# Causal attention on 64-partition halves: score products and masks in pairs, a list-scheduled order, and rows copied inside SBUF

## The chip, the cores and the metric

One Trainium2 chip, 8 cores, each running the same program; a core differs from the others only in the 256 tokens that it finishes in the last layers. The causal attention, which is changed here, is computed in full by every core. The metric is the device time of the slowest core in microseconds (us), median of the runs. The profile is one execution on the slowest core.

## The reference

Eight layers on x of 2048 tokens by 128 features; one of them, the fifth, is the causal attention (B = 1 here after reshaping to T = 2048, 16 heads of 8 features):

```python
x_proj = x @ Wqkv + bqkv
q = x_proj[:, :, :C].reshape(B, n_head, T, hd)
k = x_proj[:, :, C:2 * C].reshape(B, n_head, T, hd)
v = x_proj[:, :, 2 * C:].reshape(B, n_head, T, hd)
att = jnp.einsum('bhtd,bhsd->bhts', q, k) * (1.0 / jnp.sqrt(jnp.float32(hd)))
att = jnp.where(causal, att, jnp.float32(-jnp.inf))
att = jax.nn.softmax(att, axis=-1)
y = att @ v
```

The layers around it (linear attention, two feed-forward layers, a delta rule, two mixtures of experts, a bilinear attention) are not changed.

## The kernel before

`program` runs the layers as stages, one after the other, with a barrier of all engines between stages. `causal_attention` (L800) normalises x, then its stage `cap` prepares the rows: PE forms q, k and v for 16 tiles of 128 tokens, DVE adds the bias (L914), PE turns them so that features lie on partitions, ACT copies them (`flat`), and q and k are each split into three bf16 parts, high, middle and low (`parts`; ACT L897, DVE L922, L924, L926). SP writes every part to the DRAM tensor `ca_rows` (L843), in the six pairings of parts of q and k whose products are summed: 6 x 8 = 48 rows for each head. Pool fills `qs`, `ks` and other tiles (L856 and after).

`quads` (L932) works on four heads at a time. A quad's rows are loaded from `ca_rows` into `qs` and `ks` (L988, L989), where `ks` holds two heads on the two halves of the partitions and `qs` has a tile of its own for each head, zero on the other half, so that a product over all 128 partitions takes one head alone. A block is 512 queries (c = 3, 2, 1, 0) of a quad, 16 blocks in all. For each block:

- maxima: 128 queries x up to 512 keys of scores (PE L1020, on the diagonal with a mask product L1023), reduced by DVE (L1134); 640 in all, through three PSUM banks.
- turn and spread: the negated maxima are turned by PE (L1066), split into three bf16 rows by DVE (L1147 to L1151), and brought by SP through DRAM under the rows of q (L996, L999), so that the next product subtracts them.
- weights: 128 keys x up to 512 queries (PE L1038, mask L1041), exponentials by ACT (L1114); 640 in all, through three banks, and six once the maxima are over. Four heads of one tile of 128 keys are a cell; there are 160 cells, 64 of them on the diagonal.
- values: four products of 32 columns each (L1055) side by side in f32 for one cell; ACT copies the sums (L1103), PE turns them (L1076) and DVE divides (L1157, L1158).

The order of PE's queue is written by a rule: `due[n]` says how many maxima are issued by cell n, with 72 ahead of the first cell and then 4.3 for each cell; ACT and DVE follow in the same order. `project` multiplies with Wproj.

## Time and profile before

| | us |
|---|---|
| median of 3 runs (1634.55 to 1679.07) | 1635.35 |
| the profiled execution's own time | 1617.76 |
| its span, core 4 (all cores 1606.7 to 1616.0) | 1616.0 |
| PE busy (its share of the span) | 1345.7 (83%) |
| DVE busy | 1018.5 (63%) |
| ACT busy | 611.2 (38%) |

The causal attention takes some 550 us of the span. Busy times are shares over stages with different limits, so they are to be read phase by phase. Granted clock 1.00 is 2.4 GHz, 0.50 is 1.2 GHz. A product's row has its start and its duration; the pace of a stream of products is the distance of their starts.

### The profile page before, as it was taken

What the parts mean: (1) busy time and instruction counts of PE and PEld (TensorE: products, weight loads), DVE (VectorE), ACT (ScalarE), POOL (GpSimd) and SP (SyncE); (2) the same over time, 40 slices, a digit from 0 to 9 for tenths busy, and PEclk for the clock granted to TensorE, in tenths of its full rate; (3) what the DMA queues carried; (4) which work ended last, traced back from release to release, by engine and by line L of the source; (5) the groups of instructions that cost most, each with busy time, mean ns of one, the idle gap of its engine ahead of it and who ended that gap; (6) DMA issues with size and microseconds to landing.
All of it is one profiled execution on the core that took longest, in us unless ns stands there. A gap on an engine that the chain in (4) does not pass through costs nothing. (4 is left out here: it accounts for less than half of the span.)

```text
span 1616.0 us, 27923 instructions; the slowest of 8 cores (1606.7 to 1616.0 us)
## 1 busy us (share of the span) xinstructions
PE 1345.7 (83%) x11086; PEld 729.2 (45%) x11086; DVE 1018.5 (63%) x2107; ACT 611.2 (38%) x1180; POOL 399.9 (25%) x305
## 2 busy tenths in 40 slices
PE   3775468999968636999999999995995998999984
PEld 1232257888855311334333334344672443444433
DVE  3998456767643748888888888417736755444413
ACT  2010331000014311666666666874751023444332
POOL 2666224221010800000000000000003632776760
PEclk8998577999958758999999999996997999999996
DMA  4000100000000151002002000003001100000001
GB/s 120 0 0 0 28 15 2 4 3 3 3 1 4 58 152 32 10 2 42 2 2 42 3 1 2 2 1 108 1 1 31 40 9 1 1 1 1 1 1 40
DMA packets 16425, 31.28 MB, mean 19 GB/s; under 512 B 5508, under 2 KB 9732, under 8 KB 15772
## 3 DMA queue, kind: packets, MB, share of 16 engines
q1 hardware_dynamic: 16296, 29.50, 6.7%
q8 instruction: 88, 1.44, 0.4%
q14 instruction: 41, 0.34, 0.1%
HBM read 22.67 MB, written 6.62 MB: 18 GB/s over the span
## 5 line engine op out<-in xcount | busy, mean ns | idle before, releaser
L1134 DVE TENSOR_REDUCE caq_most<-caq_s 128x1 f32<-128x512 f32 (+3 forms) x640 | 347.4, 604 | 81.6 <-PE caq_s L1020 47.3
L1114 ACT ACTIVATE caq_pt<-caq_s 128x512 f32<-128x512 f32 (+3 forms) x640 | 296.2, 541 | 189.1 <-PE caq_s L1038 131.6
L1020 PE MATMUL caq_s<-ca_ks,ca_qs 128*128 128x512 bf16 (+3 forms) x640 | 226.0, 360 | 41.4 <-DMA ca_ks<-ca_rows 23.1
L1038 PE MATMUL caq_s<-ca_qs,ca_ks 128*128 128x512 bf16 (+3 forms) x640 | 213.0, 352 | 6.4 <-DMA ca_qs<-ca_row 5.9
L1055 PE MATMUL caq_pv<-caq_pt,ca_vh 128*32 128x512 f32 (+3 forms) x1280 | 150.0, 541 | 2.0 <-ACT caq_os L1103 2.0
L1995 DVE TENSOR_REDUCE bas_most<-bas_s 128x2 f32<-128x1024 f32 x64 | 77.8, 1222 | 87.3 <-PE bas_s L1868 87.2
L1038 PEld LDWEIGHTS caq_s<-ca_qs,ca_ks 128*128 128x128 bf16 x640 | 61.5, 98 | 143.1 <-ACT caq_pt L1114 94.6
L1020 PEld LDWEIGHTS caq_s<-ca_ks,ca_qs 128*128 128x128 bf16 x640 | 62.6, 98 | 113.3 <-DVE caq_most L1134 67.6
L1964 ACT ACTIVATE ahead_room<-bas_s 128x1024 f32<-128x1024 f32 x64 | 65.5, 1024 | 126.2 <-PE bas_s L1885 125.5
L1882 PE MATMUL bas_s<-ba_qT,ba_kT 64*128 64x256 f32 x512 | 89.8, 428 | 1.6 <-ACT ahead_room L1964 0.8
L1986 POOL TENSOR_TENSOR ahead_room<-ahead_room 128x512 f32<-128x512 f32 x56 | 71.0, 1268 | 51.6 <-ACT ahead_room L1964 51.6
L1124 POOL COPY ca_vh<-ca_vall 128x512 f32<-128x512 f32 x4 | 2.4, 615 | 308.4 <-PE caq_pv L1055 291.1
L1988 POOL TENSOR_TENSOR ahead_room<-ahead_room 128x512 f32<-128x512 f32 x56 | 70.9, 1265 | 4.4
L1897 PE MATMUL bas_pv<-ahead_room,ba_v 128*64 128x256 f32 x512 | 69.3, 392 | 0.1
L456 POOL TENSOR_TENSOR la_sq<-la_st,la_phi 128x512 f32<-128x512 f32 x36 | 55.2, 1540 | 42.3 <-DVE la_st L386 42.3
L275 PE MATMUL la_acc<-la_sq,la_pick 128*128 128x512 f32 x72 | 42.9, 692 | 22.6 <-POOL la_sq L456 22.5
L186 POOL TENSOR_TENSOR m1ln_rstd<-m1ln_ve,mhalf 128x8 f32<-128x8 f32 x2 | 3.3, 1670 | 221.5 <-DVE m1ln_ve L129 221.5
L1023 PE MATMUL caq_s<-ca_later,identb 128*128 128x128 bf16 x256 | 57.0, 223 | 0.0
L1882 PEld LDWEIGHTS bas_s<-ba_qT,ba_kT 64*128 64x128 f32 x512 | 38.6, 184 | 39.8 <-ACT ahead_room L1964 21.7
L1563 ACT ACTIVATE dr_out<-drr_outs 128x128 f32<-128x128 f32 x16 | 4.4, 278 | 136.7 <-PE drr_outs L1525 136.7
L1477 PE MATMUL drr_bank<-drr_AT,drr_ma 64*64 64x64 f32 x1280 | 55.3, 219 | 0.1
L1041 PE MATMUL caq_s<-ca_earlier,identb 128*128 128x128 bf16 x256 | 54.0, 219 | 0.0
(396 smaller groups left out, 2504.2 us busy)
## 6 DMA issues: line engine op xcount, KB each, us to landing
ca_rows<-ca_parts SPq DMA_DIRECT2D x12, 512.0 KB
ca_qs<-ca_rows SPq DMA_DIRECT2D x16, 192.0 KB
ca_ks<-ca_rows SPq DMA_DIRECT2D x16, 192.0 KB
bak_w<-in_ba_w SPq DMA_DIRECT2D x8, 320.0 KB, 2.8
m_up<-in_moe_up SPq DMA_DIRECT2D x2, 640.0 KB
m_down<-in_moe_down SPq DMA_DIRECT2D x2, 640.0 KB, 7.7
la_cos<-in_la_cos SPq DMA_DIRECT2D x1, 1024.0 KB
la_sin<-in_la_sin SPq DMA_DIRECT2D x1, 1024.0 KB
```

Source lines behind the costliest of these rows:

```text
L1020: mm = nc.tensor.matmul(s1[m % RING][:, 0:width], qs[q % 2][:, h, i * P:(i + 1) * P], ks[q % 2][:, h // 2, k * CH:k * CH + width], start=T ...
L1023: mm = nc.tensor.matmul(s1[m % RING][:, width - P:width], identb[:, :], later[:, :], start=False, stop=True)
L1038: mm = nc.tensor.matmul(bank(j)[:, lo:CH], ks[q % 2][:, h // 2, k * P:(k + 1) * P], qs[q % 2][:, h, c * CH + lo:(c + 1) * CH], start=True, ...
L1055: mm = nc.tensor.matmul(pv[h * VW:(h + 1) * VW, lo:CH], vh[q % 2][:, k, h, :], pt[n % SLOTS][:, h, lo:CH], start=k == 0, stop=n == last_ce ...
L1114: nc.scalar.activation(pt[n % SLOTS][:, h, lo:CH], bank(j)[:, lo:CH], ACT.Exp, scale=scale).then_inc(S("exp"), 1)
L1134: nc.vector.tensor_reduce(most[b % 2][:, h, i, k:k + 1], s1[m % RING][:, 0:width], AX.X, ALU.max).then_inc(S("max"), 1)
L1882: nc.tensor.matmul(s2[:, h, k, :], kT[head(h), p, (KT * m + k) * P:(KT * m + k + 1) * P], qT[head(h), p, :], start=True, stop=False)
L1897: mm = nc.tensor.matmul(pv[p % 2][head(h), 0:OWN], v[:, KT * m + k, p, head(h)], pt[n % SLOTS][:, h, k, :], start=m == 0 and k == 0, stop= ...
L1964: nc.scalar.activation(pt[n % SLOTS][:, :, :, :].rearrange("p h k q -> p (h k q)"), s2[:, :, :, :].rearrange("p h k q -> p (h k q)"), ACT.Exp,
L1986: pool.tensor_tensor(total, total, item[:, :, 0, :], ALU.add).then_inc(S("first"), 1)
L1988: pool.tensor_tensor(total, total, item[:, :, 1, :], ALU.add).then_inc(S("acc"), 1)
L1995: nc.vector.tensor_reduce(most[p % 2][:, t, c, :], scores(j), AX.X, ALU.max).then_inc(S("most"), 1)
```

## The change

- The DRAM tensor `ca_rows` goes. `stack` copies rows from `parts` to `qs` and `ks` inside SBUF, 24 copies for a quad, each with 8, 16 or 24 rows of one head. In `cap` those of the first quad are issued as the parts become ready.
- `qs` holds two heads on its two halves, as `ks` does. Score products take 48 (maxima) or 51 (weights) rows of one half. Pool no longer fills `qs` and `ks`.
- A mask is added for two heads of a pair together by four products of 64 partitions and 64 columns, with `pick` and `block_mask`, which are put together from 12 small loads and some fills.
- The order of maxima, weights, values, turns and finishes comes from `work_order`, a list scheduler with costs of its own; PE, ACT and DVE follow its list.
- Maxima, turns and finishes share a ring of four banks (`freed`); weights have three throughout; `pt` has four slots, where it had three.

```diff
-        qs = [S.sb(f"qs{s}", [P, HEADS, T], BF16) for s in range(2)]
+        qs = [S.sb(f"qs{s}", [P, 2, T], BF16) for s in range(2)]
         ks = [S.sb(f"ks{s}", [P, 2, T], BF16) for s in range(2)]
-        onesb, zerosb = S.sb("onesb", [3, 2 * T], BF16), S.sb("zerosb", [3, T], BF16)
+        onesb = S.sb("onesb", [3, 2 * T], BF16)
...
+        def stack(sp, q, s, g, landed):
+            n, at = PARTS - g, (0, 3 * D, 5 * D)[g]
+            for h in range(HEADS):
+                own = slice(D * (HEADS * q + h), D * (HEADS * q + h + 1))
+                src = parts[own, 0, g, :].unsqueeze(1).to_broadcast([D, n, T]) if s == 0 else parts[own, 1, 0:n, :]
+                at_head = P // 2 * (h % 2) + at
+                sp.dma_start((qs, ks)[s][q % 2][at_head:at_head + n * D, h // 2, :], src).then_inc(landed, 16)
...
                 def _(sp):
-                    for part, s in ((0, 0), (1, 0), (0, 1), (2, 0), (1, 1), (2, 1)):
...
+                    sp.wait_ge(R("ones"), 1)
...
-                    sp.wait_ge(R("rows"), 16 * 16)
+                    sp.wait_ge(R("blank"), 2)
+                    for at in (0, H):
+                        sp.dma_start(pickf[at + 1:at + H, 0, 0:H - 1], W["ident"][0:H - 1, 0:H - 1]).then_inc(R("pieces"), 16)
...
+                    for s, g, name in ((0, 0, "high"), (0, 1, "middle"), (1, 2, "high"), (0, 2, "low"), (1, 1, "middle"), (1, 0, "low")):
+                        sp.wait_ge(R(name), s + 1)
+                        stack(sp, 0, s, g, R("rows"))
+                    sp.wait_ge(R("rows"), 16 * (4 + 2 * PARTS * HEADS))
                 @block.gpsimd
                 def _(pool):
+                    pool.memset(onesb[:, :], 1.0).then_inc(R("ones"), 1)
+                    pool.memset(pickf[:, :, :], 0.0).then_inc(R("blank"), 1)
+                    pool.memset(blockf[:, :, :], -1e30).then_inc(R("blank"), 1)
...
+                    dve.wait_ge(R("pieces"), 16 * 12)
+                    dve.wait_ge(R("whole"), 4)
+                    nc.vector.tensor_copy(pick[:, :, :], pickf[:, :, :]).then_inc(R("mask"), 1)
+                    nc.vector.tensor_copy(block_mask[:, :, :], blockf[:, :, :]).then_inc(R("mask"), 1)
...
+def work_order(blocks, cells, items, rings, slots):
+    HEADS, R = 4, 0.10
+    LATENCY, SWITCH, CHAIN, MASK, SHORT = 0.20, 0.15, 4.2, 0.11, 0.7
+    NEVER = 1e9
+    columns = lambda k, c: CH - max(0, k - TC * c) * P
+    last_item = {b: m for m, (b, i, k, h) in enumerate(items)}
+    first_cell, last_cell = {}, {}
+    for n, (b, k) in enumerate(cells):
+        first_cell.setdefault(b, n)
+        last_cell[b] = n
+    order, mode, partner = [], "rows", None
+    tile, issue, act, dve = [0.0, 0.0], 0.0, 0.0, 0.0
+    exp_end, freed, negated, shifted, copied = [], [], {}, {}, {}
+    values_end = []
+    to_turn, to_finish = [], []
+    m = 0
+    def start(kind, half):
+        t = max(issue + 0.027, tile[half]) if half is not None else max(tile)
+        return t if mode == kind else max(issue, max(tile)) + SWITCH
+    ring_free = lambda: freed[len(freed) - rings[1]] + R if len(freed) >= rings[1] else 0.0
+    while len(values_end) < len(cells) or to_finish:
+        j, v = len(exp_end), len(values_end)
+        choices = []
+        if j < HEADS * len(cells):
+            n, h = divmod(j, HEADS)
+            ready = exp_end[j - rings[0]] + R if j >= rings[0] else 0.0
+            if h == 0 and n == first_cell[cells[n][0]]:
+                ready = max(ready, shifted.get(cells[n][0], NEVER))
+            if n - slots < v and ready < NEVER:
+                t = max(start("rows", h % 2), ready)
+                choices.append((t + 0.05 * max(0.0, min(act - t, 2.0)), act, t, "weights"))
+        if m < len(items):
+            t = max(start("rows", items[m][3] % 2), ring_free())
+            choices.append((t + 0.05 * max(0.0, min(dve - t, 2.0)), dve, t, "maxima"))
+        if v < len(cells) and HEADS * v + HEADS <= j:
+            b = cells[v][0]
+            ready = exp_end[HEADS * v + HEADS - 1] + R
+            if v == first_cell[b] and b:
+                ready = max(ready, copied.get(b - 1, NEVER) + R)
+            if ready < NEVER and not (to_finish and v == last_cell[b]):
+                t = max(start("columns", None), ready)
+                hungry = (j < HEADS * len(cells) and act - t < SHORT) or (m < len(items) and dve - t < SHORT)
+                choices.append((t + (1.2 if hungry and j // HEADS - v < slots - 1 else 0.0), 0.0, t, "values"))
+        if to_turn:
+            t = max(start("turn", None), negated[to_turn[0]] + R, ring_free())
+            choices.append((t, -5.0, t, "turn"))
+        if to_finish:
+            t = max(start("turn", None), copied[to_finish[0]] + R, ring_free())
+            choices.append((t - 1.0 if issue > copied[to_finish[0]] else t + 0.3, 0.0, t, "finish"))
+        t, what = min(x for x in choices if partner in (None, x[3]))[2:]
+        issue, partner = t, None
+        if what == "weights":
+            b, k = cells[n]
+            width, diagonal = columns(k, blocks[b][1]), k >= TC * blocks[b][1]
+            mode, tile[h % 2] = "rows", t + width / 2400 + (MASK if diagonal else 0.0)
+            act = max(act, tile[h % 2] + LATENCY) + 0.012 + 0.000985 * width
+            exp_end.append(act)
+            order.append((what, j))
+            partner = what if diagonal and h % 2 == 0 else None
+        elif what == "maxima":
+            b, i, k, h = items[m]
+            c = blocks[b][1]
+            width = min(CH, (TC * c + i + 1) * P - k * CH)
+            mode, tile[h % 2] = "rows", t + width / 2400 + (MASK if k == c else 0.0)
+            dve = max(dve, tile[h % 2] + LATENCY) + 0.06 + 0.00106 * width
+            freed.append(dve)
+            if m == last_item[b]:
+                dve += 0.23
+                negated[b] = dve
+                to_turn.append(b)
+            order.append((what, m))
+            partner = what if k == c and h % 2 == 0 else None
+            m += 1
+        elif what == "values":
+            b, k = cells[v]
+            mode, end = "columns", t + columns(k, blocks[b][1]) / 600 + 0.02
+            tile = [end, end]
+            values_end.append(end + LATENCY)
+            if v == last_cell[b]:
+                act = max(act, end + LATENCY) + 0.53
+                copied[b] = act
+                to_finish.append(b)
+            order.append((what, v))
+        elif what == "turn":
+            b = to_turn.pop(0)
+            mode, tile = "turn", [t + 0.12, t + 0.12]
+            dve = max(dve, t + 0.37) + 0.27
+            freed.append(dve)
+            dve += 1.0
+            shifted[b] = dve + CHAIN
+            order.append((what, b))
+        else:
+            b = to_finish.pop(0)
+            mode, tile = "turn", [t + 0.45, t + 0.45]
+            dve = max(dve, t + 0.7) + 0.5
+            freed.append(dve)
+            order.append((what, b))
+    return order
...
+    SLOTS, WRING, MRING = 4, 3, 4
+    order = work_order(blocks, cells, items, (WRING, MRING), SLOTS)
+    use = {step: n for n, step in enumerate(step for step in order if step[0] in ("maxima", "turn", "finish"))}
...
+                def stack_quad(q):
+                    for s in range(2):
+                        for g in range(PARTS):
+                            stack(sp, q, s, g, S(f"stack{q % 2}"))
...
                     if b == 0:
-                        stack(1)
-                    if c == order[q][0] and 0 < q < QUADS - 1:
+                        stack_quad(1)
+                    if c == NC - 1 and 0 < q < QUADS - 1:
                         sp.wait_ge(S("weights"), HEADS * (last_cell[NC * q - 1] + 1))
-                        stack(q + 1)
+                        stack_quad(q + 1)
...
+                    if m == first_item[b] and c == NC - 1 and q:
+                        pe.wait_ge(S(f"stack{q % 2}"), 16 * 2 * PARTS * HEADS * ((q + 1) // 2))
+                    if use["maxima", m] >= MRING:
+                        pe.wait_ge(S("freed"), use["maxima", m] - MRING + 1)
                     width = min(CH, (i + 1) * P - k * CH)
-                    last = k == c
-                    mm = nc.tensor.matmul(s1[m % RING][:, 0:width], qs[q % 2][:, h, i * P:(i + 1) * P],
-                                          ks[q % 2][:, h // 2, k * CH:k * CH + width], start=True, stop=not last)
-                    if last:
-                        mm = nc.tensor.matmul(s1[m % RING][:, width - P:width], identb[:, :], later[:, :], start=False, stop=True)
-                    mm.then_inc(S("maxima"), 1)
-                def weights(n, h):
+                    mm = nc.tensor.matmul(ring(("maxima", m))[:, 0:width], qs[q % 2][rows(h, ROWS), h // 2, i * P:(i + 1) * P],
+                                          ks[q % 2][rows(h, ROWS), h // 2, k * CH:k * CH + width], start=True, stop=k != c)
+                    if k != c:
+                        mm.then_inc(S("maxima"), 1)
+                    elif h % 2:
+                        for half in range(2):
+                            for x in (m - 1, m):
+                                at = width - P + HALF * half
+                                mm = nc.tensor.matmul(ring(("maxima", x))[:, at:at + HALF], pick[rows(items[x][3], HALF), half, :],
+                                                      block_mask[rows(items[x][3], HALF), 0, :], start=False, stop=half == 1)
+                                if half:
+                                    mm.then_inc(S("maxima"), 1)
...
+                    pe.wait_ge(S("freed"), use["turn", b] - MRING + 1)
+                    nc.tensor.transpose(ring(("turn", b))[0:HEADS * TC, 0:P], negm[b % 2][:, :], ident[:, :]).then_inc(S("turned"), 1)
...
+                for what, x in order:
+                    if what == "maxima":
+                        maxima(x)
+                    elif what == "weights":
+                        weights(x)
+                    elif what == "values":
+                        values(x)
+                    elif what == "turn":
+                        turn(x)
+                    else:
+                        finish(x)
```

The masks of the weights follow the same pattern with `pick` 2 and 3. The DVE instructions keep their shapes.

## Rows read from the trace of the kernel before

**Rows 1.** Windows by phase: length, busy us (count) of five engines, clock, DMA, GB/s

```profile
571.50:593.60 22.10, 0.00 (x0) 0.00 (x0) 0.00 (x0) 1.28 (x1) 1.17 (x2) 0.50 0.73 189
593.60:640.10 46.50, 31.91 (x89) 7.49 (x89) 41.66 (x78) 0.00 (x0) 0.00 (x0) 0.76 0.01 2
640.10:1028.40 388.30, 377.58 (x2650) 147.91 (x2654) 329.89 (x675) 256.06 (x543) 1.23 (x2) 1.00 0.07 14
1028.40:1083.00 54.60, 50.84 (x418) 18.21 (x417) 4.34 (x15) 47.23 (x114) 0.00 (x0) 1.00 0.01 2
```

**Rows 2.** Waits from 640 to 1028 us, DVE and PE: total, times, longest

```profile
DVE caq_most L1134 <- PE caq_s L1023: 29.3, 38, 4.7
DVE caq_most L1134 <- PE caq_s L1020: 24.4, 51, 1.7
...
PE caq_s L1020 <- DVE caq_most L1134: 8.3, 26, 1.1
```

**Rows 3.** Timeline of one full cell: start, us, engine, line, operation

```profile
759.64 2.48 DVE L1134 TENSOR_REDUCE caq_most<-caq_s 128x1 f32<-128x512 f32 x4 [0.33 <-PE caq_s L1020]
...
760.82 1.06 PE L1055 MATMUL caq_pv<-caq_pt,ca_vh 128*32 128x512 f32 x8
...
761.82 0.39 PE L1038 MATMUL caq_s<-ca_qs,ca_ks 128*128 128x512 bf16 x1
...
762.26 0.38 PE L1038 MATMUL caq_s<-ca_qs,ca_ks 128*128 128x512 bf16 x1
...
763.65 0.64 PE L1055 MATMUL caq_pv<-caq_pt,ca_vh 128*32 128x512 f32 x4
```

**Rows 4.** Timeline at the first chain, and a diagonal cell's mask

```profile
633.76 0.42 PE L1066 MATMUL caq_misc<-ident,caq_negm 128*16 128x128 f32 x1
...
640.12 0.61 PE L1038 MATMUL caq_s<-ca_qs,ca_ks 128*128 128x512 bf16 x1 [5.94 <-DMA ca_qs<-ca_row]
...
675.54 0.22 PE L1041 MATMUL caq_s<-ca_earlier,identb 128*128 128x128 bf16 x1
...
675.60 0.27 PE L1020 MATMUL caq_s<-ca_ks,ca_qs 128*128 128x256 bf16 x1
```

**Rows 5.** Timeline of PE in the bilinear attention

```profile
1350.73 0.39 PE L1868 MATMUL bas_s<-bas_kb,bas_qb 64*128 64x512 bf16 x2 [0.20 <-DVE bas_most L1995]
1351.05 0.60 PE L1921 MATMUL bas_yT<-bas_kb,bas_onesb 128*128 128x512 bf16 x2
```

**Rows 6.** Timeline of the preparation

```profile
535.08 6.92 POOL L856 MEMSET ca_qs<- 128x8192 bf16 x1 [4.55 <-POOLq L40]
...
535.12 6.97 DVE L910 CAST ca_later<-ca_maskf 128x128 bf16<-128x128 f32 x1 [1.95 <-PEq L40]
535.12 5.46 PE L870 MATMUL cap_proj<-ca_wqkv,UT 128*128 128x384 f32 x8 [1.43 <-PEq L40]
...
542.67 8.01 PE L870 MATMUL cap_proj<-ca_wqkv,UT 128*128 128x384 f32 x24 [2.09 <-DVE cap_xq L914]
...
560.01 3.08 DVE L924 CAST ca_parts<-ca_y 128x2048 bf16<-128x2048 f32 x1
...
567.86 1.23 DVE L924 CAST ca_parts<-ca_y 128x2048 bf16<-128x2048 f32 x1
...
569.12 2.29 DVE L926 TENSOR_TENSOR ca_parts<-ca_y,ca_parts 128x2048 bf16<-128x2048 f32 x1
...
593.69 2.60 PE L1020 MATMUL caq_s<-ca_ks,ca_qs 128*128 128x512 bf16 x5 [23.14 <-DMA ca_ks<-ca_rows]
```

**Rows 7.** An issue of SP, and the window in which rows come in

```profile
639.41 0.42 SPq L989 DMA_DIRECT2D ca_ks<-ca_rows  x1
...
640.00:645.00 5.00, 4.88 (x24) 2.36 (x28) 2.48 (x7) 4.07 (x8) 0.00 (x0) 0.65 1.02 197
```

**Rows 8.** Windows of PE's clock, columns as in rows 1

```profile
250.00:255.00 5.00, 3.88 (x16) 3.08 (x16) 3.47 (x6) 2.19 (x4) 0.00 (x0) 0.50 0.00 0
...
613.00:616.00 3.00, 1.96 (x6) 0.48 (x5) 3.00 (x6) 0.00 (x0) 0.00 (x0) 1.00 0.00 0
```

217 lines of the change are left out of this document (83 added, 134 removed).

## Prediction

> **What bounds the kernel now.** I first read the windows that cut the causal attention into its phases [rows 1]: after the preparation of the rows (535 to 571.5 us) a stretch in which no compute engine works (571.5 to 593.6), row maxima alone (593.6 to 640.1), maxima, weights and values together (640.1 to 1028.4), and a tail without maxima (1028.4 to 1083.0). Nothing outside 535 to 1083 us is touched. In the long phase PE is busy 377.6 of 388.3 us at full clock, DVE 329.9, ACT 256.1. So PE is the bound there, and the waits say the same: DVE waits 53.7 us for score products, in 89 places, while PE waits for DVE only 8.3 us [rows 2]; ACT is idle a third of the phase. One cell of full width shows how [rows 3]: from the start of one set of value products (760.82) to the next (763.65) pass 2.83 us. Of it 1.00 us is values, the rest eight score products that start 0.22 us apart, and 0.1 us. DVE works 2.48 us of it, on four reductions. The tail is paced by PE and ACT together, and the empty stretch before 593.6 by DMA: the first product waited 23.1 us for it [rows 6].
>
> **Preparation: DRAM is left out.** Today the rows go out to DRAM and come back; the third part of k is ready at 569.12 + 2.29 = 571.4 us, the first product starts at 593.7 [rows 6]. Two things change.
> First, DVE's two casts of the masks stand first in its queue and take 6.9 us each while Pool fills `ca_qs` [rows 6], the very length of that fill. They go, and so do the fills of `qs` and `ks`. The casts hold the bias additions up to 542.1, and PE, whose ring of four banks is full after four products (eight rows, 5.46 us at the lower clock), stands behind them. Without the casts PE goes on at 540.6; the twelve products left took 8.0 us after the casts [rows 6], so all is over some 8.5 us after 540.6 instead of 542.7, and I count 2.3 us. Another cast, L924, takes 3.08 us where its second instance takes 1.23, again beside a Pool fill: 1.9 us more. The last part is ready at about 567.2, 4.2 us earlier. The added wait of DVE for 12 small loads stands ahead of the splits: SP issues them behind a Pool fill half as long as that of `ca_qs` (3.5 us) and four copies of ones, 16 issues of 0.42 us or, with more rows, about 1, so they land between 547 and 556. The first high part is due near 555 (560.01 less a subtraction of 2.3 and the 2.3 gained). I cost it at 0; if it lands 3 us late, all splits are 3 us late. The new product masks need no further wait.
> Second, after the last part only four copies of 96 KB remain. Issue is 0.42 us each [rows 7], 1.7 us; 384 KB at the 197 GB/s that rows coming into these tiles show [rows 7] take 2.0 us, and landing some 2 us; the stage change about 1.2. The first product starts at 567.2 + 6.9, near 574, that is **19.5 us** earlier. No row shows a copy from SBUF to SBUF. Bounds: at twice the 197 GB/s it gains 1 us more; at a quarter of 197 GB/s the 1.5 MB from 555 on take 31 us and only 5 us are gained. I take the middle since source and target are those of nearby rows.
> Here the Trainium skill bears on it, in DMA: Bandwidth & Descriptors, section Why a DMA increments its semaphore by 16 and not by 1: a transfer is spread over the largest number of engines, at most 16, that divides the slowest dimension of both sides. The new sources have 8 partitions, so by it 8 engines carry them, and at half the rate the last 384 KB take 2 us longer: 17.5 instead of 19.5. No row of before shows it, and the sum stands without it.
>
> **Scores on halves.** 640 score products for maxima and 640 for weights stay, each now on 64 of the 128 rows of the array. Two that stand beside each other on different halves can run together. The bilinear attention shows it: two 64x128 products of 512 columns lie within 0.39 us, and the next 128x128 product starts 0.32 us after the first, the change of tiling included [rows 5]. Two products on the whole array take 0.44 [rows 3]. `work_order` gives a fixed list, which I wrote out for its order alone; none of its times is used. Of the neighbours in it that are both score products, 953 stand on different halves and 193 on the same, so pairing mostly holds. A full cell costs PE 1.00 (values) + 4 pairs x 0.215 + 0.2 for changes of tiling = 2.06 us, against 2.83 now and 2.48 for DVE. PE is no longer the bound; DVE's reductions are next.
> Masks: today one product of 128 columns each, 0.06 us from start to start [rows 4], two for a pair of heads, 0.12. The change makes it four of 64 columns. Lower bound: half the columns, on two halves at once, 0.06 a pair; upper bound: each as long as a whole one today, 0.24. I take 0.14, near the row: 256 pairs x 0.02, 5 us of PE time, all hidden under PE's slack of 0.4 us a cell. At the upper bound 31 us of PE, of which half shows in diagonal cells.
>
> **The order, the four banks, the last tile.** The listing has 81 maxima before the first weights (72 now), then maxima and weights about one for one. The chain that turns a block's maxima into rows in `qs` (PE 633.76, weights start 640.12) leaves PE without work for 5.9 us [rows 4], and DVE has 4.8 us without work in that phase [rows 1]; with maxima issued into that gap I count **3.5 us** gained. The turn and finish now share the maxima's banks; their DVE work is the same.
> Long phase: DVE's 329.9 us stay. Upper bound of the time: the present 388 us; lower bound 333, DVE never waiting. With four banks (2.5 us of reductions, against 1.0 us of values in between) and a PE with slack I take DVE busy at 95%: 347 us, **41 us** gained.
> Tail: the listing leaves 90 exponentials behind the last maxima, today 108. ACT had 47.2 us for 114 instructions in that phase [rows 1], 0.414 each; 94 take 39 us, gaps and the last finish 4: 43 instead of 54.6, **11.5 us** gained.
> SP gets 24 issues for each quad where it had 8 or 12, 10 us at 0.42; they stand behind the same waits as now, and the next block's rows are due 20 us or more later. Hidden; if not, a block's weights start up to 6 us late, three times.
>
> **Sum.** 19.5 + 3.5 + 41 + 11.5 = 75.5 us off the profiled execution's 1617.8, 1542. The median of the runs lies 17.6 us above that execution, so 1635.35 - 75.5 = **1560**.
>
> **Rivals.** Chance of the forecast, 1545 to 1585: 0.62.
> 1. Better: DVE at 99% in the long phase (14 us more) with copies at twice the rate (1), and up to 8 us more where chains of later blocks hide too: 1537 to 1545. Chance 0.08.
> 2. Slow copies: all as forecast, but only 5 us gained in the preparation and two quads late: 1575 to 1590. Chance 0.07. For it: no row shows such a copy.
> 3. The order does not feed DVE better. PE is in order; a weights product that waits for its bank holds up the maxima behind it, and DVE's 53.7 us of waits stay. Gain 19.5 + 3.5 + 11.5: 1601. For it: DVE waits in 89 places today. Against: PE has no slack today to catch up. Chance 0.13.
> 4. The change does not do what it says: the halves do not run together here. Then PE keeps 2.83 us a cell, 5 to 30 us of masks come on top, and only the preparation and the chain gain: 23 us less up to 15 of masks that show: 1612 to 1627. Against it: the pairs of [rows 5]. Chance 0.05.
> 5. Slower than before: PE's clock. A thinner stream of products could leave the clock at its lower level, 1.2 GHz, in the long phase. From 250 to 255 us it stays at 0.50 while PE is busy 3.88 of 5 us; from 613 to 616 it is 1.00 while PE is busy 1.96 of 3 [rows 8]. The forecast has PE busy about 80%. At 0.50 all that is array time doubles: a full cell about 3.9 us; a diagonal one has 5/8 of the columns, 2.5 with its masks. 96 x 3.9 + 64 x 2.5 are 534 us, with the 46 us ahead, less PE's 17 of maxima in it, 563 instead of 489.4 (593.6 to 1083.0), less 19.5: 54 us slower, 1689. It decides from 75.5 / (75.5 + 54) = 0.58 of the time at the lower clock. Against it: at that clock PE would be without gaps, and after 640.1, in dense work, the clock is back at 1.00 over the phase. Chance 0.05.
> The Trainium skill's TensorE: Matmul & The Clock Gate (What's actually happening) makes the throttled clock the default which activity releases; by that rule this rival is the one to fear, with the price just worked out.
>
> **Numbers.** The range 1535 to 1600 takes in cases 1, 2 and half of 3. About 2% (33 us) is what a measurement of this kernel can tell from no change; the line is at 1602.6. Faster: forecast, 1, 2 and over half of 3, 0.85. Within 2%: the rest of 3 and 4, 0.10. Slower by over 2%: 0.05.
>
> **What would show it.** First score product at 571 to 577 us; no time over 1.5 us for the mask casts; in the long phase DVE busy above 92%, PE below 90% and its granted clock 1.00; two 64x128 products within 0.4 us; last maximum near 965, end of the division near 1008. Wrong if score products of both halves start 0.2 us apart, if the copies take over 8 us after the last split, if DVE still waits 50 us for products, or if the clock falls at the start of each block.

## The result: faster by 2.2%, under half of the forecast gain

| | before | after |
|---|---|---|
| median of the runs | 1634.96 us | 1598.72 us (1592.46 to 1601.66) |
| ratio, with 95% interval | 1 | 0.978 (0.975 to 0.980) |
| first score product | 589.5 | 574.0 |
| head: first product to first weights | 46.8 | 44.7 |
| long phase: to the last maximum | 388.3 | 366.2 (357.0 to 372.8) |
| tail: to the end of the last division | 54.5 | 59.7 (59.7 to 61.3) |

The last four rows are medians over the eight cores of the profiled execution. The gain is 36 us where 75.5 were forecast; the phases give 15.5 + 2.1 + 22.1 - 5.2 = 34.5 of it. All later phase times are such medians; the windows shown are of one core each. Ratios and intervals compare only executions in which no die ran slower than the other at a lower clock.

The windows of the slowest core (7), in the columns of [rows 1], answer to those: preparation, last copies, head, long phase, tail.

```profile
535.00:567.00 32.00, 22.44 (x94) 15.50 (x92) 20.55 (x23) 17.20 (x18) 5.42 (x11) 0.75 0.21 39
567.00:575.30 8.30, 0.00 (x0) 0.03 (x1) 0.00 (x0) 0.00 (x0) 0.01 (x1) 0.50 0.35 73
575.30:620.00 44.70, 40.16 (x124) 9.53 (x125) 43.78 (x85) 1.28 (x1) 1.15 (x2) 0.50 0.00 1
620.00:988.00 368.00, 340.04 (x3152) 121.76 (x3151) 321.47 (x670) 262.09 (x564) 1.23 (x2) 0.95 0.07 15
988.00:1048.00 60.00, 48.93 (x392) 15.43 (x391) 4.22 (x15) 41.20 (x93) 0.00 (x0) 0.91 0.01 1
```

The stretch without a compute engine shrank from 22.1 us to 9.6 (ScalarE's last copy ends at 565.64, PE starts at 575.30). In the long phase PE is still busy 340 of 368 us; the change from [rows 1] that matters is the column of the clock, 0.95 and 0.91 where it was 1.00. (Clocks in the text are shares of 2.4 GHz.) The same two phases on core 5, which runs the same list:

```profile
624.40:981.40 357.00, 328.80 (x3151) 119.93 (x3150) 321.31 (x669) 261.85 (x564) 1.23 (x2) 0.98 0.08 16
981.40:1041.10 59.70, 49.07 (x396) 15.51 (x392) 4.36 (x16) 41.34 (x93) 0.00 (x0) 0.91 0.01 1
```

Core 5's phase is 11 us shorter. Its clock is still at the head's 0.50 for the first 11.2 us, then holds at 1.00 until it falls once near the end:

```profile
624.40:635.60 11.20, 11.20 (x57) 2.97 (x60) 8.36 (x16) 6.84 (x14) 0.00 (x0) 0.50 0.40 77
635.60:973.50 337.90, 310.12 (x3032) 114.43 (x3024) 307.08 (x640) 251.23 (x543) 1.23 (x2) 1.00 0.07 14
```

One fall on core 7, in windows of 2 us:

```profile
788.00:790.00 2.00, 1.45 (x16) 0.63 (x15) 2.00 (x5) 1.88 (x5) 0.00 (x0) 1.00 0.00 0
790.00:792.00 2.00, 1.59 (x29) 0.99 (x29) 2.00 (x6) 1.88 (x5) 0.00 (x0) 1.00 0.00 0
792.00:794.00 2.00, 2.00 (x13) 0.56 (x16) 1.14 (x3) 0.87 (x2) 0.00 (x0) 0.52 0.00 0
794.00:796.00 2.00, 2.00 (x16) 0.24 (x8) 0.00 (x0) 0.09 (x1) 0.00 (x0) 0.62 0.00 0
796.00:798.00 2.00, 1.26 (x22) 0.80 (x21) 1.85 (x3) 1.68 (x6) 0.00 (x0) 1.00 0.00 0
```

In the timeline there, first on core 7, then the same group of products on core 5:

```profile
791.97 3.57 PE L1172 MATMUL caq_pv<-caq_pt,ca_vh 128*32 128x512 f32 x16
...
795.91 1.45 ACT L1209 ACTIVATE caq_pt<-caq_s 128x256 f32<-128x256 f32 x4 [3.04 <-PE caq_s L1156]
796.08 1.46 DVE L1238 TENSOR_REDUCE caq_most<-caq_s 128x1 f32<-128x512 f32 x2 [2.93 <-PE caq_s L1125]
```

```profile
794.63 1.92 PE L1172 MATMUL caq_pv<-caq_pt,ca_vh 128*32 128x512 f32 x16
```

With PE busy 70 to 80% the clock fell, just ahead of two cells' value products. They took 3.57 us instead of 1.92, and DVE and ACT, both busy in full before, stood idle about 3 us. This is what a fall costs: its half speed matters because dense work follows the thin stretch.

The waits of the long phase on core 7, as in [rows 2]: DVE now waits 39.7 us in 42 places instead of 53.7 in 89, fewer and longer.

```profile
DVE caq_most L1238 <- PE caq_s L1125: 24.4, 27, 3.6
DVE caq_most L1238 <- PE caq_s L1133: 15.3, 15, 2.2
```

The preparation, against [rows 6] and [rows 7]:

```profile
546.94 0.43 DVE L932 CAST ca_pick<-cap_pickf 128x512 bf16<-128x512 f32 x1 [1.38 <-DMA cap_blockf<-in_ca_mask]
...
552.06 7.42 SPq L831 DMA_DIRECT2D ca_qs<-ca_parts  x8
...
560.38 1.23 DVE L941 CAST ca_parts<-ca_y 128x2048 bf16<-128x2048 f32 x1
561.64 2.29 DVE L943 TENSOR_TENSOR ca_parts<-ca_y,ca_parts 128x2048 bf16<-128x2048 f32 x1
...
564.90 6.36 SPq L831 DMA_DIRECT2D ca_ks<-ca_parts  x8
...
575.30 1.04 PE L1125 MATMUL caq_s<-ca_ks,ca_qs 48*128 48x512 bf16 x4 [10.30 <-PEq L40]
```

And the tail's PE and ACT, from the trace's timeline: two cells and a change of block.

```profile
1001.13 1.06 PE L1172 MATMUL caq_pv<-caq_pt,ca_vh 128*32 128x512 f32 x8
...
1003.21 0.39 PE L1148 MATMUL caq_s<-ca_qs,ca_ks 51*128 51x512 bf16 x1 [0.47 <-ACT caq_pt L1209]
...
1003.70 1.06 PE L1172 MATMUL caq_pv<-caq_pt,ca_vh 128*32 128x512 f32 x8
...
1010.36 3.08 PE L1172 MATMUL caq_pv<-caq_pt,ca_vh 128*32 128x512 f32 x16
```

```profile
1014.07 1.57 ACT L1209 ACTIVATE caq_pt<-caq_s 128x512 f32<-128x512 f32 x3 [3.18 <-PE caq_s L1148]
...
1018.20 2.07 ACT L1209 ACTIVATE caq_pt<-caq_s 128x512 f32<-128x512 f32 x4 [0.59 <-PE caq_s L1148]
```

A cell lasts 1003.70 - 1001.13 = 2.57 us where ACT needs 2.07 for its four exponentials: PE waits for one of three banks (0.47 us), then ACT for PE. Before, the weights had six banks once the maxima were over. The ring is not the tail's whole loss. With all rows and the same ring of three (a3 below) a full cell takes 2.56 us too, but the tail is 52.8 us: there the clock never falls, and over the diagonal cells of a block the value groups start 5.65 us apart, here 6.67, both at the full clock. First core 5 here, then core 5 of a3:

```profile
997.23 1.06 PE L1172 MATMUL caq_pv<-caq_pt,ca_vh 128*32 128x512 f32 x8
1003.90 0.85 PE L1172 MATMUL caq_pv<-caq_pt,ca_vh 128*32 128x512 f32 x4
```

```profile
1020.31 1.07 PE L1150 MATMUL caq_pv<-caq_pt,ca_vh 128*32 128x512 f32 x8
1025.96 0.64 PE L1150 MATMUL caq_pv<-caq_pt,ca_vh 128*32 128x512 f32 x4
```

### The profile page after: what moved, and what is told of

It is laid out like the page before. It is cut to its first block and busy times, and to the rows that moved or that the text cites. A ratio compares the mean times of both kernels' runs of the same rounds, so it can differ in the third digit from the quotient of the medians.

```text
span 1590.7 us, 29004 instructions; the slowest of 8 cores (1573.8 to 1590.7 us)
## 1 busy us (share of the span) xinstructions
PE 1324.1 (83%) x11598; PEld 705.3 (44%) x11598; DVE 1004.2 (63%) x2107; ACT 610.7 (38%) x1180; POOL 376.8 (24%) x306
## 5 line engine op out<-in xcount | busy, mean ns | idle before, releaser
L1238 DVE TENSOR_REDUCE caq_most<-caq_s 128x1 f32<-128x512 f32 (+3 forms) x640 | 340.5, 603 | 53.4 <-PE caq_s L1125 36.3
L1125 PE MATMUL caq_s<-ca_ks,ca_qs 48*128 48x512 bf16 (+3 forms) x640 | 182.9, 380 | 21.4 <-PEq L40 10.3
L1148 PE MATMUL caq_s<-ca_qs,ca_ks 51*128 51x512 bf16 (+3 forms) x640 | 176.6, 359 | 28.1 <-ACT caq_pt L1209 26.0
L1172 PE MATMUL caq_pv<-caq_pt,ca_vh 128*32 128x512 f32 (+3 forms) x1280 | 159.9, 596 | 0.6
L1148 PEld LDWEIGHTS caq_s<-ca_qs,ca_ks 51*128 51x128 bf16 x640 | 48.8, 94 | 156.6 <-ACT caq_pt L1209 118.0
L1125 PEld LDWEIGHTS caq_s<-ca_ks,ca_qs 48*128 48x128 bf16 x640 | 53.1, 95 | 92.5 <-DVE caq_most L1238 71.3
L1172 PEld LDWEIGHTS caq_pv<-caq_pt,ca_vh 128*32 128x32 f32 x1280 | 30.8, 115 | 58.5 <-issue 36.6
L1580 PE MATMUL drr_bank<-drr_A,drr_mt 64*64 64x64 f32 x1280 | 49.7, 220 | 2.1 <-POOL drr_AT L1558 1.9
```

What stands on the lines that cost most here:

```text
L1125: mm = nc.tensor.matmul(ring(("maxima", m))[:, 0:width], qs[q % 2][rows(h, ROWS), h // 2, i * P:(i + 1) * P], ks[q % 2][rows(h, ROWS), h / ...
L1148: mm = nc.tensor.matmul(s2[j % WRING][:, lo:CH], ks[q % 2][rows(h, ROWS + 3), h // 2, k * P:(k + 1) * P], qs[q % 2][rows(h, ROWS + 3), h / ...
L1172: mm = nc.tensor.matmul(pv[h * VW:(h + 1) * VW, lo:CH], vh[q % 2][:, k, h, :], pt[n % SLOTS][:, h, lo:CH], start=k == 0, stop=n == last_ce ...
L1238: nc.vector.tensor_reduce(most[b % 2][:, h, i, k:k + 1], ring(("maxima", m))[:, 0:width], AX.X, ALU.max).then_inc(S("freed"), 1)
L1580: mm = nc.tensor.matmul(dst[rows(q), h, :], still[rows(q), h, :], moving[rows(q), h, :], start=True, stop=True)
```

## Experiments

| kernel (its maxima banks) | ratio to before (95%) | long phase, clock | tail, clock |
|---|---|---|---|
| before: all rows, old order, 3 maxima banks | 1 | 388.3, 1.00 | 54.5, 1.00 |
| a1 before, rows copied SBUF to SBUF | none | 389.2, 0.99 | 54.5, 1.00 |
| e1 all rows, old order, 4 banks | 0.992 (0.987 to 0.998) | 376.2, 0.99 | 65.0, 1.00 |
| a3 all rows, listed order, 4 banks | 0.976 (0.968 to 0.984) | 375.9, 1.00 | 52.8, 1.00 |
| d3 all rows, listed order, 3 banks | 1.002 (0.996 to 1.007) | 414.5, 0.98 | 44.7, 1.00 |
| a2 halves, old order, 4 banks | 0.996 (0.989 to 1.003) | 370.4, 0.96 | 77.8, 0.75 |
| after: halves, listed order, 4 banks | 0.978 (0.975 to 0.980) | 366.2, 0.95 | 59.7, 0.91 |
| b4 halves, listed order, 3 banks | 1.006 (1.004 to 1.009) | 424.8, 0.86 | 51.3, 0.90 |
| a4 after without mask products | 0.978 (0.965 to 0.991) | 361.8, 0.93 | 59.3, 0.80 |
| b2 after, 5 weights banks in the tail | 0.967 (0.965 to 0.969) | 369.1, 0.94 | 45.7, 0.96 |
| c1 a3, 5 weights banks in the tail | 0.976 (0.973 to 0.980) | 375.8, 1.00 | 46.1, 1.00 |
| d1 b2 on 64 rows of each half | 0.969 (0.967 to 0.971) | 356.9, 0.98 | 45.6, 0.96 |
| e2 d1 with its fills out of the way | 0.966 (0.958 to 0.973) | 355.6, 0.99 | 45.6, 0.96 |

In the kernels with before's own code (before, a1) turns and finishes have a bank beside the three; in all others they share the banks counted here. The border between long phase and tail is the last maximum, and it moves with the order: behind it ACT still has 109 exponentials to start under the old rule (before, a1, a2, e1: 108 or 109), 88 with the list and four banks, 76 with the list and three, 75 in d2. Where these differ, long phase and tail have to be read together.

**Parts of the change** come first, each undone or done alone.

**a1_copies_only.** The kernel before, with the new copies in place of the way over DRAM:

```diff
-sp.dma_start(rows_of[...], parts[...])
+src = parts[own, 0, g, :].unsqueeze(1).to_broadcast([D, n, T]) if s == 0 else parts[own, 1, 0:n, :]
+sp.dma_start(dst, src).then_inc(landed, 16)
```

> The kernel before with one part of the change: the first quad's rows and the later ones are copied from SBUF to SBUF by 24 copies a quad; full-array products, three banks and the old order stay. If the preparation's gain is its own (the profile after shows the first product 18 us earlier), 16 to 19 us less than before, 1616 to 1619. If the copies of later quads disturb the products, less than that.

Measured: no ratio, as too few executions compare; the lowest are 1608.4 against 1618.8 us, not 16 to 19 apart. The phases are those of before to 1 us; the first product is at 582.9 instead of 589.5. Cores reach this stage at times some us apart, so it is better counted from the end of the last split: 13.6 us instead of 22.2, and 11.4 with the whole change. So the copies alone, with the casts and fills left as they were, give 8.6 us.

**a2_old_order.** The changed kernel with the rule that ordered the steps before:

```diff
-order = work_order(blocks, cells, items, (WRING, MRING), SLOTS)
+order = old_order(blocks, cells, items)
```

> The kernel after with the old rule's order (72 maxima ahead, 4.3 for each cell), halves, masks in pairs, four banks and copies kept. If the list order is what gives the gain in the long phase, this loses it: 1612 to 1620. If the halves give it whatever the order, within 5 us of the 1599 of the kernel after. If the list order itself holds DVE back, faster: 1585 to 1593.

Measured: 0.996, nearly all lost. The long phase is 370, only 4 us longer than with the list; the tail is 77.8 at a clock of 0.75, with 108 exponentials behind the last maximum instead of 88. The list earns its keep in the tail.

**a3_full_array.** The changed kernel without the halves:

```diff
-qs[q % 2][rows(h, ROWS), h // 2, i * P:(i + 1) * P], ks[q % 2][rows(h, ROWS), h // 2, ...]
+qs[q % 2][:, h, i * P:(i + 1) * P], ks[q % 2][:, h // 2, ...]
-pick[rows(items[x][3], HALF), half, :], block_mask[rows(items[x][3], HALF), 0, :]
+identb[:, :], later[:, :]
```

> The kernel after with score products and masks on all 128 rows again (a tile for each head, zero on the other half), the list order, four banks and copies kept. Theory (PE was the bound and the halves relieve it, the clock takes part of it back): the long phase is as before, 385 to 390 us with clock 1.00, time 1612 to 1620. Rival (the halves give nothing, since PE's clock falls whenever PE is relieved): 1595 to 1602.

Measured: 0.976, the same as the whole change. Its windows (long phase, tail, core 7):

```profile
622.30:997.30 375.00, 371.08 (x2699) 151.39 (x2698) 324.13 (x670) 260.88 (x564) 1.23 (x2) 1.00 0.07 15
997.30:1050.00 52.70, 47.53 (x353) 15.29 (x352) 4.29 (x16) 40.19 (x93) 0.00 (x0) 1.00 0.00 1
```

So the halves, the largest part of the edit, bring little net: 9.7 us less in the long phase (366.2 against 375.9), 6.9 more in the tail, and 2.2 less between the last split and the first product (11.4 against 13.6, the fills and the copies of ones are other here). Some 5 us are left, and the interval of the ratio is too wide to show them.

**a4_no_masks.**

```diff
-start=True, stop=k != c)
-if k != c:
+start=True, stop=k != c or m > 15)
+if k != c or m > 15:
```

> The kernel after without the masks' products but for the first pair of each kind (causality inside the diagonal tiles is left out): 1016 of 1024 short products fewer. If they are hidden under DVE's work, within 6 us of 1599. If PE is still the bound in the cells on the diagonal because of them, 15 to 25 us less.

Measured: 0.978, as with the masks (causality is left out of nearly all diagonal tiles here). The long phase times its clock falls from 347 to 350 us to 338 to 340, but the clock falls with it, from 0.95 to 0.93; 4 us are left and the total doesn't tell them.

The second round took the tail's ring, the fourth bank, and two ways of keeping the clock up.

**b4_three_banks.**

```diff
-SLOTS, WRING, MRING = 4, 3, 4
+SLOTS, WRING, MRING = 4, 3, 3
```

> The changed kernel with three maxima banks instead of four, the order listed anew for three. It tells what the fourth bank is worth. If the fourth bank is what feeds VectorE better in the long phase (388 us before, 376 us with the full array and the listed order), the phase goes back by some 8 to 12 us, to 375 to 380, and the ratio to before is about 0.983 to 0.985. If it is the order that does it, the long phase stays within 3 us of 366 and the ratio at 0.977.

Measured: 1.006; the long phase is 424.8, not 375 to 380 and not 366, and the tail 51.3. Both together are 476.1 us against 425.9 with four banks. The bank is worth far more than I thought, and the list needs it. One bank of PSUM is unused here: before, turns and finishes had it, and now they share the ring of three.

**b5_held_clock.** b4, and:

```diff
+spare = S.ps("spare", [P, CH])
 elif what == "values":
+    if n < over:
+        filler(256)
     values(x)
...
+    if n > over and x % 2:
+        filler(512)
```

`filler` is a product of all rows into the spare bank, `over` the place of the last maximum in the list; a third one, of 512 columns, stands behind odd heads of the maxima in the head.

> The kernel with three maxima banks, and in the spare eighth bank products of all 128 rows that nobody reads: 256 columns ahead of each group of values products, 512 behind each odd head in the head of the phase and behind each odd weights product in the tail. Theory one, the halves let TensorE's clock fall and that costs some 10 us in the long phase and 7 in the tail: the clock is then 1.00 from the head to the end, the tail near 53 us instead of 60, and the long phase 5 to 10 us under that of the kernel with three banks and no such products, in spite of some 17 us of added TensorE time at the full clock (160 x 0.107). Rival, the lower clock is only a sign that TensorE waits, and costs nothing: the clock rises too, but the tail stays at 60 and the long phase gets longer by up to 17 us.

Measured: 1.025 (1.023 to 1.028); long phase 452.8 at clock 0.86 against 424.8 at 0.86, head 48.3 at 0.50, tail 51.3 at 1.00. Inconclusive for the long phase: products beside the dense values did not keep the clock up there, so its price was not tested. In the tail they did, 1.00 against 0.90, and the time stayed 51.3. That does not show that the clock is free there: with the added products a full cell takes 2.71 us (core 7 below) where it takes 2.56 without them, so what the clock gave back and what they cost came out even.

```profile
1093.81 1.06 PE L1173 MATMUL caq_pv<-caq_pt,ca_vh 128*32 128x512 f32 x8
...
1096.52 1.07 PE L1173 MATMUL caq_pv<-caq_pt,ca_vh 128*32 128x512 f32 x8
```

**b2_tail_banks.** The list, too, is written for five banks behind the last maximum:

```diff
+depth = 5 if m >= len(items) else rings[0]
...
+bank = lambda j: s2[j % WRING] if j < wide else (s2 + s1[0:2])[(j - wide) % 5]
-mm = nc.tensor.matmul(s2[j % WRING][:, lo:CH], ...
+mm = nc.tensor.matmul(bank(j)[:, lo:CH], ...
```

> The changed kernel with five banks for the weights products once the maxima are over, the other two for turns and finishes. Theory one, the tail is bounded by its ring of three at TensorE's pace: a full cell there goes from 2.56 us to ScalarE's 2.07, the tail from 60 to 52 or 53 us, the whole 5 to 8 us under the changed kernel (ratio to before 0.973 or 0.974). Rival, the lower clock of thin stretches makes each cell as slow whatever the ring: tail 58 to 62.

Measured: 0.967 and a tail of 45.7, 6 us below what theory one gave. Long phase and tail on core 6:

```profile
618.40:987.80 369.40, 341.66 (x3152) 123.40 (x3151) 321.00 (x670) 261.97 (x565) 1.23 (x2) 0.94 0.08 15
987.80:1031.80 44.00, 39.97 (x393) 14.10 (x391) 4.33 (x16) 38.26 (x93) 0.00 (x0) 1.00 0.01 2
```

Where the clock holds, the tail is 44.0 us; 43 was forecast. ACT's run over the first block shows the ring gone:

```profile
991.97 16.75 ACT L1217 ACTIVATE caq_pt<-caq_s 128x512 f32<-128x512 f32 x39 [1.10 <-PE caq_s L1156]
```

**b1_warm_head.**

```diff
     maxima(x)
+    if n < head and items[x][3] % 2:
+        nc.tensor.matmul(s2[0][:, :], pick[:, 0, :], ..., start=True, stop=True)
```

> The changed kernel with one product of all 128 rows by 512 columns that nobody reads behind each pair of maxima in the head (46 us from the first product to the first weights). The clock of the head was 0.50 throughout. If the low clock of the head costs time, the head is shorter (44.7 us to 42 or less) and the first ten microseconds of the long phase run at 1.00, 2 to 4 us in all. Rival, VectorE sets the head whatever the clock (98% busy there): head 44 to 45, total within 1 us.

Measured: 0.981 (0.975 to 0.987), head 46.7 at 0.50 instead of 44.7, long phase 367.8. The added product cost 2 us and did not raise the clock though PE was busy 43.9 of 46.7 us (core 0). That the head's low clock costs nothing is shown by a3: there the clock of the head is 0.75 and the head 44.7 us all the same. DVE sets the pace (its idle time there is 1 us of 44.7).

The third round asks whether few rows or empty time let the clock fall, with the tail's five banks in all four kernels.

**c1_full_tail.** a3 with the edit of b2.

> Score products on all 128 rows in the listed order with four maxima banks, and the five weights banks of the tail that took the halves' tail from 59.7 to 45.7 us. Clock 1.00 as without them, long phase 375 to 376, tail from 52.8 us to 44 to 47, so 6 to 8 us under the full array without them: ratio to before 0.970 to 0.972. Were the halves worth something in the whole, this stays 4 us or more over the halves with the same tail (0.9672); if the halves are worth nothing, both are within 2 us.

Measured: tail 46.1 as expected, long phase 375.8; the ratio, 0.976, is above the expected 0.970 to 0.972, and its interval overlaps a3's. From the first product on it is 8 us behind b2 (466.8 against 458.8), and by the ratios, each to its own runs of before, 15: with the tail repaired the halves do pay.

**c2_full_weights.** c1, and:

```diff
-qs[q % 2][:, h, i * P:(i + 1) * P], ks[q % 2][:, h // 2, ...]
+qs[q % 2][rows(h, ROWS), h, i * P:(i + 1) * P], ks[q % 2][rows(h, ROWS), h // 2, ...]
```

> The kernel before this one, only with the maxima products on 48-row halves, two heads at once (masks and weights products stay on all 128 rows). Theory one, TensorE's clock falls where only products of half the rows run, and the long phase is 347 to 350 us of work divided by the clock: with half of the score products on all rows the clock holds at 0.99 to 1.00, and the long phase falls below both, to 350 to 362, if TensorE's busy time leaves room (372 us busy with all rows, 328 with none and no dips; the middle is 350). Ratio 0.958 to 0.965. Rival, products of different kinds do not overlap and the clock falls as before: long phase 368 to 378, ratio 0.968 to 0.973.

Measured: 1.008 (1.004 to 1.013), both theories off. From the first weights product on, core 5, long phase alone:

```profile
623.00:1050.00 427.00, 424.15 (x2690) 140.97 (x2689) 332.82 (x669) 269.91 (x562) 1.23 (x2) 0.99 0.06 13
```

The clock is 0.99 and PE has next to no gap, yet the phase is 51 us longer than with all rows, for the same products and columns. The timeline of the same core shows where it goes:

```profile
700.19 0.39 PE L1123 MATMUL caq_s<-ca_ks,ca_qs 48*128 48x512 bf16 x2
700.51 0.60 PE L1141 MATMUL caq_s<-ca_qs,ca_ks 128*128 128x512 bf16 x2
701.05 0.39 PE L1123 MATMUL caq_s<-ca_ks,ca_qs 48*128 48x512 bf16 x1
```

Two 48-row products still run side by side (both within 0.39 us), but what follows them starts 0.32 us after them, and two 128-row products with a 48-row one behind take 0.54. In c1 neighbours of 512 columns start 0.22 us apart whatever their kind. So each change between 48 and 128 rows costs some 0.1 us, and the trace has some 790 of them in this phase, 79 us by estimate; 124 pairs that start together give back up to 0.21 us each, 26 us. The difference, 53, is near the 51 measured.

**c3_filled_rows.** b2, and:

```diff
+if h % 2 == 0:
+    nc.tensor.matmul(bank(j)[:, lo:lo + P], parts[:, 0, 0, 0:P], parts[:, 1, 0, 0:P], start=True, stop=True)
 mm = nc.tensor.matmul(bank(j)[:, lo:CH], ...
```

> The halves with the tail's five banks, and ahead of each pair of weights products one product of 128 rows by 128 columns into the same bank, overwritten by the product behind it. It adds some 17 us of TensorE time in the long phase (320 x 0.053) in just the stretches where TensorE is busy 70 to 80% ahead of a fall of the clock (755 to 763 and 788 to 792 us in the changed kernel's core 7). Theory one, the falls come from thin activity: fewer of them, clock 0.98 to 1.00, long phase 352 to 362 in spite of the added work. Rival, the clock falls with the halves whatever stands between them: clock 0.93 to 0.96 and the long phase 375 to 390.

Measured: 0.979 (0.974 to 0.983). Long phase of core 0:

```profile
619.80:994.10 374.30, 369.12 (x3425) 141.86 (x3424) 324.42 (x670) 264.58 (x564) 1.23 (x2) 0.98 0.08 15
```

The added products did hold the clock (0.98), so thin activity is what lets it fall. But they cost more than they gave: the phase is 374.2 us against 369.1. PE's busy time rose by 27 us (341.7 to 369.1), not by 17, and it became the bound again.

**c4_tail_queues.** b2, and on the queue of GpSimd, no longer on that of SyncE:

```diff
+for g, name in ((2, "high"), (1, "middle"), (0, "low")):
+    pool.wait_ge(R(name), 2)
+    stack(pool, 0, 1, g, R("rows_k"))
```

> The halves with the tail's five banks, and the first quad's copies of keys issued by GpSimd's queue while SyncE issues those of queries. The last issue ended at 571.3 us, 7.4 us behind the last split (563.9), as SyncE takes 0.6 to 0.9 us for each of the last twelve. If the issue is what the first product waits for, it starts 3 to 5 us earlier against the start of the splits (head, long phase and tail unchanged at 44.7, 366 to 369 and 45.7), ratio 0.964 to 0.966. Rival, GpSimd issues as slowly or starts late behind its fills, or the transfers themselves bound it: first product within 1 us, or later.

Measured: 0.966 (0.960 to 0.972), first product 572.7 against 574.0. These two are not to be compared as they stand, since the cores of this execution came to the stage later: the last split ends at 564.7 (median) here and at 562.6 in b2. From the end of the last split to the first product pass 7.9 us against 11.3, on every core 7.8 to 8.3 against 11.1 to 11.7. The 3.4 us are what theory one gave: SP's issuing was what the first product waited for. Core 1, where the last split ends at 562.25 + 2.29 = 564.54:

```profile
562.25 2.29 DVE L948 TENSOR_TENSOR ca_parts<-ca_y,ca_parts 128x2048 bf16<-128x2048 f32 x1
562.50 4.53 POOL L831 DMA_DIRECT2D ca_ks<-ca_parts  x8 [1.59 <-DVE ca_parts L946]
572.43 1.04 PE L1136 MATMUL caq_s<-ca_ks,ca_qs 48*128 48x512 bf16 x4 [6.84 <-PEq L40]
```

The ratio's interval is too wide to show them in the whole.

Last, what widens the rows without adding a product, and what divides order from bank.

**d1_64_rows.** b2, and likewise in the weights products:

```diff
+pool.memset(qs[s][:, :, :], 0.0)
+pool.memset(ks[s][:, :, :], 0.0)
-qs[q % 2][rows(h, ROWS), h // 2, ...], ks[q % 2][rows(h, ROWS), h // 2, ...]
+qs[q % 2][rows(h, HALF), h // 2, ...], ks[q % 2][rows(h, HALF), h // 2, ...]
```

> The halves with the tail's five banks, each score product on all 64 rows of its half instead of 48 or 51 (the rows between are zeros; GpSimd fills them first, and SyncE clears the three rows of the maxima again for the third and fourth quads). Same number of products, columns and banks. Theory one, what TensorE's clock looks at grows with the rows in use: fewer falls, clock 0.97 to 1.00 in the long phase against 0.94 to 0.95, long phase 350 to 358 against 369, and a head not wholly at 0.50. Rival, rows of zeros are nothing to it, or it is the empty time between products that counts: clock and phase as with 48 rows, 0.94 to 0.95 and 366 to 370.

Measured: long phase 356.9 at 0.98, against 369.1 at 0.94, on the same list, products, columns and banks; only the rows in use differ, and those added give zeros (in the maxima three of the added rows of `ks` hold ones, against zeros in `qs`). Core 4:

```profile
623.80:981.50 357.70, 329.15 (x3152) 120.26 (x3151) 320.91 (x670) 261.88 (x565) 1.23 (x2) 0.98 0.08 16
```

The 12 us are the price of the low clock that the wider rows removed (the falls, and part of the phase's first 11 us), shown by an edit and not only by comparing cores. The head stayed at 0.50. The ratio, 0.969, hides it since the first product slipped to 582.2 behind the fills.

**d2_values_sooner.** b2, and in the listing:

```diff
-choices.append((t + (1.2 if hungry and ...
+choices.append((t + (0.0 if hungry and ...
```

> The halves with the tail's five banks, and the listing no longer puts off the values products (1.2 us in its choice) while ScalarE or VectorE is close to running dry. The price of a fall of the clock is then the length of the group of values products that it meets: at 792 us of the changed kernel 16 of them took 3.57 us in one piece, with VectorE idle 2.93 and ScalarE 3.04. Theory one, single groups in place of double ones make each fall cheaper and spread TensorE's full stretches: long phase 360 to 366. Rival, values put in when the others are hungry leave them idle more often at the full clock too: long phase 372 to 385.

Measured: 0.994 (0.992 to 0.995), long phase 407.9 at 0.88, tail 35.7, worse than either reading. The listing's delay of values is worth 39 us in the long phase, 10 of which come back in the tail (75 exponentials are left there, not 88); a fall's price can't be cut this way.

**d3_full_three_banks.** a3 with the edit of b4.

> Score products on all 128 rows in the listed order, with three maxima banks instead of four (listed anew). Against the full array with four banks (long phase 376) and the kernel before (388, the old rule's order, three banks): if the fourth bank is what took 12 us off, the long phase is 386 to 392; if the listed order is, 374 to 379. The halves with three banks took 425, because two pairs do not fit in three banks; without pairs that price should be gone.

Measured: 414.5, and a tail of 44.7. Neither reading. Part of it is the border that moved; long phase and tail together are 459.2 us, against 428.7 with four banks (a3) and 442.8 before. So the listed order with a ring of three is 16 us worse than the kernel before. It also has a bank less: before, turns and finishes had one of their own. No run tells that from the order. And the price of three banks, 30 us here, is not the pairs' alone.

**e2_64_rows_early.** d1, and:

```diff
+pool.wait_ge(R("low"), 2)
 pool.memset(qs[1][:, :, :], 0.0)
 pool.memset(ks[1][:, :, :], 0.0)
```

> Halves of 64 rows and the tail's five banks, with the fills put where nobody waits for them: GpSimd fills the masks first, then the first quad's stacks (before the first copy of rows), and the second quad's stacks behind the last split. In the run with 64 rows the first product started at 582.2 us (median over the cores) against 574.0 with 48, and the three later phases came to 446.3 against 458.8. Theory one: the delay was the fills ahead of the mask pieces and the splits, so the first product goes back to 574 to 576, with 446 behind it: ratio to before 0.958 to 0.964. Rival, the fills slow VectorE's splits or the copies wherever they stand: first product 579 or later, ratio 0.967 to 0.970.

Measured: 0.966, its lowest run 1554.8 us; first product back at 574.4, 445.9 behind it. In phases it is the best version: 574.4 + 445.9 = 1020.3 against 1046.1 for the change and 1079.0 before. The long phase of core 5:

```profile
620.20:973.90 353.70, 324.90 (x3151) 119.47 (x3151) 320.79 (x670) 262.56 (x565) 1.23 (x2) 0.99 0.08 16
```

The expected ratio, 0.958 to 0.964, was not reached. Two cores of the profiled execution were some 25 us longer outside the attention, and the interval is wide; whether it beats b2 (0.967) in the whole is not settled by the ratios.

**e1_full_old_order.** a3 with the edit of a2.

> Score products on all 128 rows with four maxima banks, in the old rule's order. Long phases so far: 388 (old rule, three banks), 376 (listed, four), 414 (listed, three). If the fourth bank alone gave the 12 us, this one's is 376 to 380; if it takes the list to use the bank, it stays at 385 to 389.

Measured: long phase 376.2, the same as with the list (375.9). So the 12 us come without the list, from the fourth bank, with the fourth slot of `pt` beside it, which no run takes away alone. In the tail this kernel loses 10 us against before (65.0 to 54.5), on the same 109 exponentials: that is the ring of three in place of six. The list gives 12 us in the tail (65.0 to 52.8), having put more exponentials ahead of the last maximum.

## Why the prediction missed

It gave 1560 us; 1598.7 were measured, inside the range of 1535 to 1600. The direction held and the size didn't.

- **Preparation: 19.5 us forecast, 15.5 measured; the issuing was mis-sized.** That the first product came at 574.0, the time forecast, is luck: it is a median, and the core read in [rows 6], which started at 593.7, comes to 578.0. There the last part is ready at 566.6, near the 567.2 forecast, as the casts and the second split shrank as said (0.43 and 1.23 us on core 7). What followed took 11.4 us instead of 6.9. Four copies were to be issued behind the last split, at 0.42 us each; SP was behind with its queue: eight were still to be issued once it came to them, at 0.8 us each (the row of 564.90 on core 7). A second queue took 3.4 us off (c4). Slow copies (rival 2) did not come. By the Trainium skill's DMA: Bandwidth & Descriptors (Why a DMA increments its semaphore by 16 and not by 1) the copies run on 8 engines, an estimate of 2 us more here. The trace shows no such 2 us: from SP's last issue to the first product pass 4.1 us, where 5.2 were counted for transfer, landing and change of stage.
- **Head and chain: 3.5 forecast, 2.1 measured.** Mis-sized only.
- **Long phase: 41 us forecast, 22 measured. This is the step that failed, at "a PE with slack".** The halves do run together, PE is no longer the bound at the full clock, and core by core the phase times its clock gives 347 to 350 us (366.2 x 0.95 = 348; 357.0 x 0.98 = 350; 372.8 x 0.93 = 347), close to the forecast's 347. That closeness is partly luck: DVE had 321 us of work there and not 330, and even at the full clock would be busy 92% of it (321 of some 349 us), not 95%; the two misses nearly cancel. What was missing was the factor. I had put the lower clock aside as a rival that takes the whole phase or nothing ("at that clock PE would be without gaps"); it came in the first 11 us of the phase and in pieces of a few microseconds, in which dense value products ran at half speed with DVE and ACT idle. That PE works in full at the lower clock was right, and it is no argument against a price: those microseconds are the price. d1 shows it by edit, c3 shows that thin activity is the cause. The prediction's own signs say it too: PE was to be busy below 90% of the phase, DVE above 92%, the clock 1.00; on core 7 they are 92%, 87% and 0.95. The chance of 0.05 was put on an all-or-nothing form of this. The Trainium skill's TensorE: Matmul & The Clock Gate (What's actually happening), by which activity releases the throttle, was weighed beside that rival; the trace agrees with it (0.50 through the thin head, 1.00 in denser work behind it, 0.94 against 0.98 with more rows in use).
- **Also in the long phase, the credit was wrong.** I tied the 95% of DVE to both the banks and the halves, and never priced them apart. The bank, with the fourth slot of `pt`, gives 12 us on all rows (e1), though PE was busy 377.6 of 388.3 us; the halves give another 10, and 19 with the clock held (d1). That [rows 2] showed DVE waiting 53.7 us in 89 places beside a PE busy 97% was the hint: a product shown as 0.38 us long starts 0.22 us after the one ahead [rows 3], so a busy PE was not a full one.
- **Masks: borne out, not tested apart.** 5 us of added masks were said to be hidden. a4 leaves nearly all masks out, the old ones too, and gives 4 us in the phase and nothing in the total.
- **Tail: -11.5 us forecast, +5.2 measured; failed.** The cost was taken as ACT's work plus gaps, from a phase in which the weights had six banks. Now they have three, and a cell takes 2.57 us instead of 2.07. The text named the maxima's fourth bank and never asked which ring the tail runs on. With five banks it is 44.0 us at the full clock (b2): 43 forecast. What's left of the miss is the clock, 45.7 at 0.96. The ring costs 6.7 us on all rows (a3 to c1, 52.8 to 46.1) and 14.0 on halves (59.7 to 45.7); why halves suffer more from it is shown only in so far as their clock falls and their diagonal cells are slower.
- **Rivals.** Rival 5's mechanism happened in part, at some 19 us (366.2 - 347) of the 129 that lay between 1560 and 1689; no case with a chance of its own held that. Rival 3 (DVE not fed better, 1601) gives nearly the measured time for the wrong reason: DVE is fed better whenever the clock is up.

With the tail's ring and most of the clock mended, e2's phases are 58.7 us under those of before, of 75.5 forecast; the rest is 4 in the preparation, 1 in the head, 8 in the long phase and 3 in the tail.

## What to carry to other kernels

When a change takes work off an engine whose clock depends on what it does, price the thin stretches too: compare cores that ran the same list at different mean clocks, and multiply phase time by clock. Before a phase is costed by its engine's work, count the banks between the two engines in that phase, since a quarter of this tail (59.7 to 45.7) hung on a ring of three. Count a start-up time from the event ahead of it on the same core, not from the start of the program: read the other way, c4's 3.4 us all but vanish. And a part that shows no gain in the whole (the halves, a3 against after) may only be hidden by a second loss: look at phases, not at totals.
